# Silu from ScalarE's own table in a fused attention and feed-forward kernel, with the stage order laid anew

## The diff under test

The tanh on ScalarE becomes a Silu that writes yfull itself, and VectorE's product for yfull is gone; as yfull is no longer twice the silu, the factor 2 on the bias row goes and the last scaling is 0.5 in place of 0.25. Before, the tanh's table also held exp, so that only the gates' logarithm asked for another; now a load of the exp and log table is placed ahead of the waits of each exp and gate stage, and a load of Silu's table ahead of the Silu's waits, wherever the last load was of the other one. The order of the loads from HBM is another. The tables of ticks (START_AT, STAGE, GATE) and of extra matmuls are nearly all new; START_AT, STAGE, GATE and WARM are left out here. The sum of AGAIN goes from 68 to 53, that of FILL from 20 to 10.

```diff
-END = [None, None, 102, 125, 185, 232, 312, 361]
+END = [None, None, 102, 125, 185, 232, 312, 360]
...
 FFN = {
-    "part0": 0, "part1": 8, "part2": 11, "part3": 16, "tanh": 16, "y": 25, "yhi": 25, "ylo": 22,
-    "fc2": 38, "z": 40,
+    "part0": 0, "part1": 8, "part2": 11, "part3": 15, "tanh": 16, "y": 1, "yhi": 24, "ylo": 23, "fc2": 38,
+    "z": 41,
 }
 
-W1_AT, W1_STEP = -88, 2
-W2 = {"bc": -41, "raw": -36, "hi": -14, "lo": 0}
+W1_AT, W1_STEP = -92, 8
+W2 = {"bc": -42, "raw": -36, "hi": -15, "lo": -1}
 W2_STEP = 5
...
-    (3, 0): 2, (7, 0): 5, (15, 0): 12, (19, 3): 1,
+    (7, 0): 3, (15, 0): 7,
 }
-AGAIN = {0: 4, 3: 1, 5: 5, 8: 8, 9: 3, 10: 10, 11: 8, 12: 11, 13: 7, 14: 9, 15: 2}
-KEYS_AHEAD, VALUES_AHEAD = -14, -18
+AGAIN = {2: 1, 3: 1, 4: 2, 5: 3, 7: 4, 8: 3, 9: 1, 10: 11, 11: 9, 12: 12, 13: 4, 14: 2}
+KEYS_AHEAD, VALUES_AHEAD = -20, -44
...
-            load_w1(0)
             load_x(2)
             load_x(3)
+            load_w1(0)
+            load_x(4)
             load_w1(1)
             load_w1(2)
+            load_w1(3)
+            load_w1(4)
+            load_w1(5)
+            load_v(1)
+            load_k(1)
+            load_x(5)
             load_w2(0)
+            load_w1(6)
             load_w2(1)
-            load_w1(3)
-            load_x(4)
-            load_w1(4)
-            load_x(5)
-            load_k(1)
-            load_v(1)
-            load_w1(5)
             load_w2(2)
-            load_w1(6)
             load_w1(7)
+            load_w2(3)
             load_x(6)
             load_x(7)
-            load_w2(3)
             load_w2(4)
...
 
                 if loaded[-1:] != [name]:
                     loaded.append(name)
-                    act.preload_act_table_set(name)
+                    if name == "silu":
+                        act.preload_act_table(ACT.Silu)
+                    else:
+                        act.preload_act_table_set(name)
 
             tables("natural_log_exp_and_others")
 
...
                     last.then_inc(s_["part_act"], 1)
                 u = unit_due("tanh", t)
                 if u >= 0:
+                    tables("silu")
                     if more(act, "part_dve", 3 * (u + 1)):
                         act.wait_ge(s_["part_dve"], 3 * (u + 1))
                     if more(act, "fc2_part", 4 * (u - YD + 1)):
                         act.wait_ge(s_["fc2_part"], 4 * (u - YD + 1))
-                    tables("exp_and_others")
-                    act.activation(ytanh[:, u % YD, :], ybuf[:, u % 2, :], ACT.Tanh, scale=0.5
-                                   ).then_inc(s_["pre_ready"], 1)
+                    act.activation(yfull[:, u % YD, :], ybuf[:, u % 2, :], ACT.Silu).then_inc(s_["y_ready"], 1)
                 u = unit_due("yhi", t)
                 if u >= 0:
                     if more(act, "y_ready", u + 1):
...
                     act.activation(yhi[:, u % YD, :], yfull[:, u % YD, :], ACT.Copy).then_inc(s_["yhi_ready"], 1)
                 c = due("exp", t)
                 if c >= 0:
+                    tables("natural_log_exp_and_others")
                     if more(act, "arg_psum", c + 1):
                         act.wait_ge(s_["arg_psum"], c + 1)
                     if more(act, "h_psum", c - 1):
...
                     act.activation(lnsc[:, :], zpsum[0][:, :], ACT.Copy).then_inc(s_["ln_ready"], 1)
                 n = gate_due("G_act", t)
                 if n >= 0:
-
+                    tables("natural_log_exp_and_others")
                     if more(act, "g_psum", n + 1):
                         act.wait_ge(s_["g_psum"], n + 1)
                     if more(act, "g_lin", n):
                         act.wait_ge(s_["g_lin"], n)
                     if more(act, "g_base", n):
                         act.wait_ge(s_["g_base"], n)
-                    tables("natural_log_exp_and_others")
                     act.activation(g_e[:, :], SC[GR:2 * GR, 1, 0:R], ACT.Abs).then_inc(s_["g_one"], 1)
                     act.activation(g_r[:, :], SC[GR:2 * GR, 1, 0:R], ACT.Relu, scale=-1.0)
                     if more(act, "g_one", 2 * n + 1):
...
                     act.activation(g_i[:, :], SC[0:GR, 1, 0:R], ACT.Copy).then_inc(s_["g_evac"], 1)
                 n = gate_due("exps", t)
                 if n >= 0:
+                    tables("natural_log_exp_and_others")
                     if more(act, "g_lin", n + 1):
                         act.wait_ge(s_["g_lin"], n + 1)
                     for k in range(PAIR):
...
                 u = unit_due("part2", t)
                 if u >= 0:
                     add_part(u, 2)
-                u = unit_due("y", t)
-                if u >= 0:
-
-                    if more(dve, "pre_ready", u + 1):
-                        dve.wait_ge(s_["pre_ready"], u + 1)
-                    if more(dve, "fc2_part", 4 * (u - YD + 1)):
-                        dve.wait_ge(s_["fc2_part"], 4 * (u - YD + 1))
-                    dve.scalar_tensor_tensor(out=yfull[:, u % YD, :], in0=ytanh[:, u % YD, :], scalar=1.0,
-                                             in1=ybuf[:, u % 2, :], op0=ALU.add, op1=ALU.mult).then_inc(s_["y_ready"], 1)
                 u = unit_due("part3", t)
                 if u >= 0:
                     add_part(u, 3)
...
                     dve.wait_ge(l_rows, 48)
                     dve.wait_ge(s_["c_srow"], 1)
                     dve.tensor_copy(stile[0:SROWS, :], s_raw)
-                    dve.tensor_tensor(sel[:, :], ident[:, 0:SROWS], ident[:, GR:GR + SROWS], ALU.add)
+                    dve.tensor_tensor(sel[:, :], ident[:, 0:SROWS], ident[:, GR:GR + SROWS], ALU.add).then_inc(s_["c_sel"], 1)
                     dve.drain()
                     dve.tensor_tensor(stile[GR:GR + SROWS, :], s_raw, stile[0:SROWS, :].bitcast(F32), ALU.subtract
                                       ).then_inc(s_["c_stile"], 1)
-                    dve.tensor_scalar(sel[:, NJ:NJ + 1], sel[:, NJ:NJ + 1].bitcast(F32), 2.0, None, ALU.mult
-                                      ).then_inc(s_["c_sel"], 1)
                 if t == START_AT["x_stats", 1] + 1:
                     gate_tables()
 
...
-                    dve.scalar_tensor_tensor(out=xr[:, c, :], in0=zpsum[m][:, :], scalar=0.25, in1=xr[:, c, :],
+                    dve.scalar_tensor_tensor(out=xr[:, c, :], in0=zpsum[m][:, :], scalar=0.5, in1=xr[:, c, :],
```

More of the change, by code:

```diff
@@ new lines @@
+    ("q_norm", 0): -290, ("wq", 0): -269, ("x_rstd", 0): -252, ("T", 0): -228, ("x_stats", 0): -218, ("T", 1): -216,
+    ("G_k", 0): -197, ("x_stats", 1): -186, ("T_act", 0): -186, ("x_stats", 2): -184, ("q_norm", 1): -158,
+    ("G_q", 0): -155, ("T_act", 1): -154, ("G_act", 0): -150, ("x_rstd", 1): -142, ("G", 0): -142,
+    ("x_rstd", 2): -140, ("score", 0): -138, ("x_rstd", 3): -138, ("stile", 0): -134, ("T", 2): -132,
+    ("q_norm", 2): -130, ("T_act", 2): -130, ("x_stats", 3): -126, ("q_norm", 3): -126, ("T_act", 3): -126,
@@ new lines @@
+    ("cum", 0): -124, ("kg", 0): -124, ("T", 3): -122, ("gmax", 0): -118, ("side_a", 0): -118, ("arg", 0): -118,
+    ("side_b", 0): -114, ("side_c", 0): -112, ("kg", 1): -112, ("rside", 0): -110, ("lin", 0): -106,
+    ("exps", 0): -102, ("exp", 0): -102, ("arg", 1): -102, ("ET", 0): -102, ("rside", 1): -100, ("score", 1): -100,
+    ("fl", 0): -94, ("fac", 0): -92, ("weigh", 0): -90, ("h", 0): -90, ("upd", 0): -88, ("weigh", 1): -84,
+    ("hout", 0): -82, ("exp", 1): -80, ("state", 0): -74, ("norm", 0): -74, ("h_stats", 0): -74, ("h_rstd", 0): -74,
@@ new lines @@
+    ("hint", 1): -72, ("ln_sb", 0): -70, ("hs", 0): -64, ("inter", 1): -62, ("ln_bc", 0): -60, ("hout", 1): -56,
+    ("x1", 0): -56, ("h", 1): -50, ("G_act", 1): -48, ("G", 1): -44, ("o_stats", 0): -44, ("o_rstd", 0): -44,
+    ("norm", 1): -42, ("hn", 0): -42, ("h_stats", 1): -36, ("coef", 0): -36, ("hT", 0): -32, ("h_rstd", 1): -32,
+    ("hs", 1): -32, ("x1", 1): -30, ("hfull", 0): -28, ("o_stats", 1): -24, ("hn", 1): -24, ("decay", 1): -22,
+    ("hhi", 0): -20, ("upd", 1): -20, ("coef", 1): -14, ("hfull", 1): -14, ("hhi", 1): -14, ("o_rstd", 1): -12,
@@ L43 @@
+    ("hT", 1): -12, ("hlo", 0): -6, ("state", 1): -4, ("hlo", 1): 0, ("r", 0): 14, ("r", 1): 42,
 }
 STAGE = {
[L46 to L49, removed]
@@ L50 @@
-    "h_stats": (-35, -40), "hs": (-35, -39), "o_rstd": (-27, -34), "x1": (-26, -28), "o_stats": (-22, -25),
-    "coef": (-16, -17), "hn": (-18, -19), "hT": (-11, -11), "hfull": (-12, -11), "hhi": (-2, -6), "hlo": (-14, -15),
-    "r": (14, 6),
+    "x_stats": (-196, -190), "x_rstd": (-193, -197), "q_norm": (-184, -180), "T_act": (-170, -178), "T": (-174, -176),
+    "rside": (-78, -78), "decay": (-65, -67), "inter": (-65, -71), "kg": (-77, -70), "hint": (-62, -68),
+    "arg": (-61, -65), "exp": (-63, -65), "score": (-61, -65), "weigh": (-58, -59), "upd": (-51, -53),
@@ L53 @@
+    "state": (-47, -52), "h": (-54, -53), "hout": (-51, -50), "norm": (-53, -51), "h_rstd": (-44, -43),
```

(27 more changed lines are left out.)

## The computation

```python
# first layer: gated linear attention (mLSTM cell) of layernorm(x) against ctx, 8 heads of 64
ig, fg = gates([q, k, v])                  # (tokens, 3*512) @ (3*512, 8) + bias, each
cs     = cumsum(log_sigmoid(fg))
log_D  = where(causal, cs[:, None] - cs[None, :], -inf) + ig[None, :]
m      = max(log_D, -1)
C      = (q @ k.T) / 8 * exp(log_D - m)
h      = (C / (maximum(abs(sum(C)), exp(-m)) + 1e-6)) @ v
x      = x + layernorm(h) * ln_scale
# second layer: the whole feed-forward block is added to x
h  = layernorm(x) * ln_gamma + ln_beta
w1 = (fc1_q - 128) * fc1_scales            # 512 x 2048, one scale for each 128 rows and column
y  = silu(h @ w1 + fc1_bias)
w2 = (fc2_q - 128) * fc2_scales            # 2048 x 512
z  = y @ w2 + fc2_bias
x  = x + (x + 0.5 * z)
```

## The kernel as it stood

| | before |
|---|---|
| median of 3 runs (lowest to highest), us | 291.51 (291.46 to 291.52) |
| the profiled execution, us | 291.5 |
| its span on the slowest core, us | 289.6 |
| PE busy, us (share) | 269.6 (93%) |
| DVE busy | 224.0 (77%) |
| ACT busy | 149.8 (52%) |
| POOL busy | 132.2 (46%) |
| ACT table loads | 6, 1283 ns each |

### One profiled run, no edit

One profiled execution on the slowest core, in us unless ns is written; L12 is line 12 of the kernel. 1 busy time (PEld: TensorE's weight loads), 2 busy tenths in 40 slices (PEclk: granted clock), 3 DMA queues, 4 the chain that ended last, 5 costly groups with the idle time before them and its releaser, 6 DMA issues.

```text
span 289.6 us, 5000 instructions; the slowest of 8 cores (285.7 to 289.6 us)
## 1 busy us (share of the span) xinstructions
PE 269.6 (93%) x1779; PEld 225.4 (78%) x1779; DVE 224.0 (77%) x514; ACT 149.8 (52%) x268; POOL 132.2 (46%) x146
## 2 busy tenths in 40 slices
PE   7998899999999996699999996799999999999994
PEld 5686777678888874489888884688889888888883
DVE  4298786899979999975997949887969957775751
ACT  1444907747555358393547468523464583535440
POOL 7131132640999971284457621563727442232321
PEclk9999959999999999899999999999999999999999
DMA  5999993300001000000033000000020000100001
GB/s 155 275 318 262 328 292 102 111 2 1 0 2 36 2 0 0 1 2 2 0 104 117 1 2 0 0 0 2 37 75 0 2 0 0 40 36 1 2 0 72
DMA packets 15390, 17.27 MB, mean 60 GB/s; under 512 B 884, under 2 KB 11252, under 8 KB 15366
## 3 DMA queue, kind: packets, MB, share of 16 engines
q1 hardware_dynamic: 15078, 16.65, 18.7%
q10 hardware_dynamic: 288, 0.31, 0.3%
HBM read 14.86 MB, written 2.10 MB: 59 GB/s over the span
## 4 chain that ended last, share of the span: by engine, by line
PE 72%; DVE 13%; ACT 4%; issue 4%; DVEq 4%; POOL 1%; POOLq 0%; ACTq 0%
PE ZZ L1007 24%; PE YY L983 17%; PE SA L1181 5%; PE ZZ L1082 4%; PE SC L954 3%; PE SC L1016 3%; DVE ybuf L679 3%; PE SC L1159 3%; PE SC L1024 2%; PE SC L1133 2%; DVE g_r L717 2%; PE SA L1144 1%; PE SC L1170 1%; PE YY L954 1%; DVE yfull L698 1%
## 5 line engine op out<-in xcount | busy, mean ns | idle before, releaser
L679 DVE SCALAR_TENSOR_TENSOR ybuf<-YY,ccol,ybuf 128x256 f32<-128x256 f32 x192 | 83.5, 476 | 23.6 <-PE YY L983 18.1
L417 POOL TENSOR_TENSOR ylo<-yfull,yhi 128x512 fp32r<-128x512 f32 x32 | 44.0, 1376 | 74.3 <-ACT yhi L529 74.3
L983 PE MATMUL YY<-hhi,w 128*128 128x256 f32 x256 | 69.0, 292 | 7.7 <-DVE ybuf L679 7.4
L983 PE MATMUL YY<-hlo,w 128*128 128x256 f32 x256 | 65.9, 281 | 0.0
L983 PEld LDWEIGHTS YY<-hhi,w 128*128 128x128 f32 x256 | 48.4, 189 | 16.5 <-DVE ybuf L679 10.6
L513 ACT ACTIVATE ybuf<-YY,ccol 128x256 f32<-128x256 f32 x64 | 32.9, 567 | 41.2 <-PE YY L983 41.0
L1007 PE MATMUL ZZ<-w2h,yhi 128*128 128x512 f32 x128 | 51.6, 403 | 0.6 <-POOL ylo L417 0.6
L983 PEld LDWEIGHTS YY<-hlo,w 128*128 128x128 f32 x256 | 48.4, 189 | 4.1
L1007 PE MATMUL ZZ<-w2h,ylo 128*128 128x512 f32 x128 | 50.8, 397 | 0.0
L1007 PE MATMUL ZZ<-w2l,yhi 128*128 128x512 f32 x128 | 50.4, 394 | 0.0
L529 ACT ACTIVATE yhi<-yfull 128x512 fp32r<-128x512 f32 x32 | 20.2, 631 | 27.7 <-DVE yfull L698 27.7
(11 more groups left out here) (143 smaller groups left out, 436.0 us busy)
## 6 DMA issues: line engine op xcount, KB each, us to landing
w_raw<-q SPq DMA_DIRECT2D x16, 512.0 KB, 10.8
kT<-ctxT SPq DMA_DIRECT2D x4, 512.0 KB, 5.6
vaug<-ctx SPq DMA_DIRECT2D x8, 256.0 KB, 4.4
out<-xr SPq DMA_DIRECT2D x8, 256.0 KB, 2.1
xr<-x SPq DMA_DIRECT2D x7, 256.0 KB, 9.4
xr<-x ACTq DMA_DIRECT2D x1, 256.0 KB, 3.6
staged<-gate_wT SPq DMA_DIRECT2D x1, 96.0 KB
ccol<-cols ACTq DMA_DIRECT2D x1, 44.0 KB, 3.5
```

What stands on the lines that cost most here:

```text
L417: pool.tensor_tensor(ylo[:, u % YD, :], yfull[:, u % YD, :], yhi[:, u % YD, :].bitcast(F32), ALU.subtract).then_inc(s_["ylo_ready"], 1)
L679: last = dve.scalar_tensor_tensor(out=acc, in0=ypsum[k % 2][:, js], scalar=s1c[:, k * NJ + j:k * NJ + j + 1], in1=acc, op0=ALU.mult, op1=A ...
L983: last = pe.matmul(ypsum[k % 2][:, js], w1[:, k, j * P:(j + 1) * P], ht[:, n % 2, k, :], start=ht is hhi, stop=ht is hlo)
```

## On the chip

New time over old: 0.9736, so faster.

The changed kernel takes 283.88 us (median; 282.91 to 286.18) against 291.51 us: the ratio is 0.9736, 95% interval 0.9691 to 0.9781, so it is 7.6 us faster. The forecast was 286.0 us with a range of 281.5 to 291.0.

What follows compares the result with a forecast made beforehand. The prediction took TensorE to bound the kernel once the feed-forward part runs. Load 1.3, product 0.6, queues 1.0, clock 0.9 and about 1.7 us elsewhere made 5.5 us: 291.5 - 5.5 = 286.0 us, range 281.5 to 291.0.

Steps and rivals of the forecast that it cites:

- the sum of 5.5 us: Whole kernel: load 1.3, product 0.6, shorter VectorE queues 1.0, clock 0.9, shorter waits elsewhere and fewer repeated matmuls about 1.7 us.
- The middle hole: TensorE's idle stretch around 110 to 120 us: load 1.3, product 0.6 and shorter VectorE queues some 1.0 us saved.
- One hole, TensorE nearly full elsewhere: Once feed-forward runs, TensorE loses time mid-kernel in one hole, working 5.81 of 10 us at 110 to 120 us.
- about 1.7 us there from shorter waits for the ybuf sums and 15 fewer repeated matmuls: Outside the middle hole, shorter waits and 15 fewer repeated broadcast matmuls would save about 1.7 us.
- The product's 27.0 us on VectorE mostly off the path: 32 products, 27.0 us of VectorE, go; one product of 0.60 us was counted in the middle hole.
- About 24 loads, 23 us more on ScalarE, which hide: On ScalarE, about 24 table loads replace 6, adding 23 us, most of which hides.
- 0.9 us of clock, in the hole: Granted clock averages 0.91 over 20 us after the middle hole, worth 1.8 us; 0.9 us of it was counted as gain.
- The rival: Added loads delay ScalarE's first ybuf sum; 8 of 22 switches on the path cost 10.2 us, giving 296.2; slower 0.15.

## Review

### Why the prediction was right, and where its terms were off

The direction and the range were right, and the time came out 2.1 us below the 286.0 us forecast: the gain was 7.6 us, not 5.5. The main cause is the place of ScalarE's table loads. Ahead of the waits, a load of 1.28 us runs while ScalarE has nothing to do; behind them it starts only when the gate's matmuls have ended, and VectorE and TensorE wait for it. With the loads moved ahead and nothing else changed, tanh and product included, the kernel before fell from 291.0 to 287.6 us (ratio 0.9874), and its quickest core, the one that loses least to the clock, from 285.0 to 281.0: about half of the gain in the kernel's time, and 4.0 us of some 6.3 on the quickest core. With the loads moved back behind the waits, the changed kernel took 292.0 us and had lost its whole gain. The traces show one place of it directly: TensorE waits for hn, the scaled attention output that ScalarE writes right behind its gate steps. On core 2 of each, hn began 3.0 us after the gate's matmuls ended in the kernel before (106.05 and 103.02 us), and 1.7 us after them with the loads ahead and nothing else changed (104.36 and 102.62). TensorE waited 2.3 us or more for hn on every core of the kernels with the loads behind the waits, and 0.4 us or less on every core of those with the loads ahead.

That the sum of 5.5 us came so near was in part luck: a gain of 2.8 us that it did not count took the place of terms that brought nothing. On the quickest cores of the two profiled executions, 285.7 and 279.4 us, the difference of 6.3 us is 2.8 in the first hole of TensorE's work (units 5 to 7 of the 32 units of the feed-forward part), 2.8 in a second hole (units 13 to 15), 0.6 behind the last unit's start, and 0.1 in all the rest.

Point by point, with two windows of the kernel before, on its slowest core (us; busy us and instructions of PE, its weight loads, DVE, ACT and POOL; granted clock; DMA share and GB/s):

```profile
30.00:40.00 10.00, 9.07 (x69) 7.35 (x68) 7.37 (x18) 6.16 (x7) 2.18 (x3) 0.76 1.00 307
...
160.00:180.00 20.00, 17.30 (x106) 14.34 (x105) 15.35 (x38) 12.29 (x24) 7.36 (x7) 1.00 0.00 1
```

- *The middle hole, where 2.9 us were to be won by the load (1.3), the product (0.6) and shorter queues on VectorE (1.0).* Right in sum: on cores at full clock the three units around it took 30.7 us before and 27.9 after. The shares were off: the load ahead alone took the stretch to 28.9, 1.8 us. The product taken out alone, with the loads behind the waits, brought nothing here (30.8 us); with Silu and the loads ahead in the old order the stretch took 28.2, and the new order made it 27.9.
- *One hole, TensorE nearly full elsewhere, and about 1.7 us there from shorter waits for the ybuf sums and 15 fewer repeated matmuls.* This is the step that was wrong and the term that was mis-sized. The gate arithmetic comes a second time among the units, in units 13 to 15, and the kernel before had a hole there too, TensorE at work for 17.30 of 20 us (the second of the two windows above). These units took 28.7 us before and 25.9 after, a gain of 2.8 us that the sum did not count. The load ahead alone gave 2.2 us of it. The waits for the ybuf sums did not shrink (7.4 and 7.3 us in the profiled cores), and the fewer repeats, all of them ahead of unit 5, bought nothing that shows: on cores whose clock had not fallen by then unit 5 starts at 97.2 to 98.0 us before and at 97.0 to 98.1 after.
- *The product's 27.0 us on VectorE mostly off the path.* Right. Taking the product out and nothing else brought the quickest core from 285.5 to 283.7 us; 0.7 us of that is behind the start of the last unit, where nothing is left to hide it (15.4 and 14.7 us). The kernel's time did not move (292.1 us): its slowest core stood at 290.1 us, against 290.0, with a mean clock of 0.988 in both.
- *About 24 loads, 23 us more on ScalarE, which hide.* Right for the new order: ScalarE is busy 22.6 us more (149.8 to 172.4), and the new order with six loads and no product took 285.7 us, no less than the changed kernel. In the old order they did not hide wholly, which the forecast did not say: units 16 to 30 took 81.2 us with Silu and its loads ahead, 80.0 with six loads and no product, and 79.5 in the kernel before. That it is the order that hides them in the new kernel (79.6 us) is likely but not shown, as the first two of these runs differ in the place of the loads as well.
- *0.9 us of clock, in the hole.* The place was wrong. The profiled core before, the slowest, has a clock of 0.91 behind the hole, but its three units took 31.1 us against 30.7 on cores at full clock: 0.4 us. Most of its lost time lies far ahead of that, where its clock averaged 0.76 from 30 to 40 us and it came to unit 5 at 101.4 us, 3.4 us behind the quickest core, which had 1.00 there with TensorE busy for the same 9.07 of 10 us (the first of the two windows). Between the slowest core and the quickest of a run lay 4.5 us before (290.0 and 285.5) and 3.1 after (282.3 and 279.2), as the mean clock rose from 0.988 to 0.996: some 1.4 us of the gain, as far as the runs of two chips can be set beside each other. No run shows which part of the change raised the clock.
- *The rival, that the added loads hold up ScalarE's first ybuf sum for 296.2 us.* It did not come: TensorE's wait for that sum is 0.2 us before and after. The change could have failed in another way, which the forecast did not see: with Silu in the old order it took 291.4 us. The values of chunk 5 stood behind two stores in SyncE's queue, TensorE waited up to 3.2 us for them, and on two of the eight cores the clock fell behind the wait, on one of them to a mean of 0.58 over 10 us. With the loads of the values put 20 ticks earlier, that of chunk 5 ahead of the stores, the same kernel took 284.8 us on another chip (ratios to the kernel before 0.9976 and 0.9799).

On the quickest core the parts nearly add up, with about 4 us for the loads ahead and 1.8 for the product, each moved alone, against 6.3 in all. The way there is less smooth. From the kernel before with its loads ahead (quickest core 281.0 us), Silu without the product, the added loads and the values earlier came to 281.8 in the old order; the new order then made it 279.2, in runs apart from these. So the new order was worth about 2.6 us with Silu, where with tanh and product and the loads behind the waits it took 296.2 us, slower than the kernel before. How it shortens the wait for the values is not settled: the load stands behind the stores there too, and TensorE waits 0 to 0.9 us over the eight cores, against 0.5 to 3.2 with Silu in the old order. Whether the old order with the values earlier (ratio 0.9799) and the new one (0.9736) differ in time at all is within their intervals.

The Trainium skill, "ScalarE: Activation LUTs", section "What ACT_TABLE_LOAD costs", gives about 1283 ns for a load and about 2.66 us for a switch with a drain. The trace agrees with the first figure, 1283 ns in all runs, and not with the second. In the changed kernel a Silu ended at 141.87 us, a load ran from 141.89, and the next activation began at 143.18, so that a whole switch took 1.31 us; in this kernel the measurement decides. Its section "Table sets: the hidden batching unit" asks to batch calls by table set. By that, 18 more loads should have cost; the run with six loads in the new order, 285.7 us, shows that there they did not, since they had idle time to run in.

### What to carry to other kernels

Where an engine must prepare something that does not depend on the data it waits for (a table, a constant, a setting), issue it ahead of the wait: here moving the loads ahead, two in each hole, took 1.8 us out of one hole and 2.2 out of the other, and no other part of this change gained as much by itself. When one stage gets faster, look in the trace at what was late but harmless before: here the load of one chunk's values, issued behind two stores, made TensorE wait 0 to 0.5 us in the kernel before and 0.5 to 3.2 us with Silu, and took back about 5 us (ratios of 0.9976 and, with the load ahead of the stores, 0.9799). And read the quickest core and the granted clock beside the kernel's time, as a gain of 1.8 us on the quickest core, from leaving out the product, did not show on the slowest (290.0 and 290.1 us).

### What was not expected of the hardware

A short wait of TensorE can cost more than itself. With Silu in the old order, behind a wait of 2.3 us for a DMA, one core's granted clock averaged 0.58 and then 0.91 over the two next stretches of 10 us, which is 10 x 0.42 + 10 x 0.09 = 5.1 us of full clock lost; in the middle of it, from 155 to 160 us, it stood at 0.50, the lower of the two levels. The units around it took 40.8 us there, against 36.1 on a core that waited 2.1 us for the same transfer and kept 1.00; these two cores ended at 289.3 and 284.4 us. So the wait alone does not decide it: four cores of that run waited 2.1 to 3.2 us and kept the full clock. Which cores lose the clock changes from run to run, and what decides it stays open.
